# The last layer norm of a two-layer graph attention kernel: part of the squares on ScalarE, the output in two halves

## What was changed

In the last layer norm the row sum is handed to ScalarE as well as to VectorE. ScalarE computes, for three of the eight blocks (one instruction each, 64 columns), the square of (row sum - 64 y) and adds it up along the row; that is 64 x 64 times the square of the centred value. VectorE centres all eight blocks into another tile, squares five of them with the factor 64 x 64, and sums these. The variance is then scaled by 1/64^3 in place of 1/64. The final multiplication is cut into two halves of four blocks, and each half is sent by a DMA of its own.

```diff
--- before.py
+++ after.py
@@ -32,6 +32,7 @@
 FE = F + 1
 FP = F + 2
 BLOCKS = N // P
+ACT_BLOCKS = 3
 GROUPS = CORES
 GB = BLOCKS // GROUPS
 GN = GB * P
@@ -274,6 +275,7 @@
         half_summed, pair_summed = sem("half_summed"), sem("pair_summed")
         plus_scaled, sums_added = sem("plus_scaled"), sem("sums_added")
         squared, root_in, root_out = sem("squared"), sem("root_in"), sem("root_out")
+        total_made, squares_summed = sem("total_made"), sem("squares_summed")
         elu_in, elu_out, out_ready = sem("elu_in"), sem("elu_out"), sem("out_ready")
         block = ctx.enter_context(nc.Block())
 
@@ -541,9 +543,11 @@
         def _(sp):
             for loaded, (first, last) in zip(x_loaded, X_PARTS):
                 sp.dma_start(x_sb[:, first:last, :], x_rows[:, first:last, :]).then_inc(loaded, 16)
-            sp.wait_ge(out_ready, 1)
-            sp.dma_start(out, num[:, :, 0:F]).then_inc(out_sent, 16)
-            sp.wait_ge(out_sent, 16)
+            for half in range(2):
+                blocks = slice(half * HALF, (half + 1) * HALF)
+                sp.wait_ge(out_ready, half + 1)
+                sp.dma_start(out[:, blocks, :], num[:, blocks, 0:F]).then_inc(out_sent, 16)
+            sp.wait_ge(out_sent, 32)
 
         @block.tensor
         def _(pe):
@@ -840,6 +844,11 @@
             nc.scalar.activation(elu_exp, tmp[:, :, 0:F], ACT.Exp).then_inc(elu_out, 1)
 
             nc.scalar.activation(warm[:, :], ones[:, 0:1], ACT.Sqrt)
+            act.wait_ge(total_made, 1)
+            for b in range(ACT_BLOCKS):
+                ins = nc.scalar.activation(tmp[:, b, 0:F], num[:, b, 0:F], ACT.Square, bias=small[:, 0, b:b + 1],
+                                           scale=-float(F), accum_out=small[:, 4, b:b + 1])
+            ins.then_inc(squares_summed, 1)
             act.wait_ge(root_in, 1)
             nc.scalar.activation(small[:, 3, :], small[:, 2, :], ACT.Sqrt).then_inc(root_out, 1)
 
@@ -1292,15 +1301,22 @@
             link(stt(y, o, 0.0, rows_before(0), ALU.max, ALU.add))
             dve.wait_ge(elu_out, 1)
             link(stt(y, elu_exp, 1.0, y, ALU.min, ALU.add))
-            link(centre(y, y, whole))
-            link(tt(o, y, y, ALU.mult))
-            link(nc.vector.reduce_sum(small[:, 0, :], o, AX.X))
-            ts(small[:, 2, :], small[:, 0, :], 1.0 / F, EPS, ALU.mult, ALU.add).then_inc(root_in, 1)
+            nc.vector.reduce_sum(small[:, 0, :], y, AX.X).then_inc(total_made, 1)
+            dve.wait_ge(total_made, 1)
+            centred, others = stage[:, 0, :, 0:F], slice(ACT_BLOCKS, GB)
+            link(stt(centred, wide(small[:, 0, :], F), -1.0 / F, y, ALU.mult, ALU.add))
+            link(stt(o[:, others, :], centred[:, others, :], float(F * F), centred[:, others, :], ALU.mult, ALU.mult))
+            link(nc.vector.reduce_sum(small[:, 4, others], o[:, others, :], AX.X))
+            dve.wait_ge(squares_summed, 1)
+            ts(small[:, 2, :], small[:, 4, :], 1.0 / F ** 3, EPS, ALU.mult, ALU.add).then_inc(root_in, 1)
             dve.wait_ge(root_in, 1)
             dve.wait_ge(root_out, 1)
             link(nc.vector.reciprocal(small[:, 3, :], small[:, 3, :]))
             square_error(small[:, 3, :], small[:, 2, :], small[:, 4, :])
-            tt(y, y, wide(small[:, 3, :], F), ALU.mult).then_inc(out_ready, 1)
+            for half in range(2):
+                blocks = slice(half * HALF, (half + 1) * HALF)
+                tt(y[:, blocks, :], centred[:, blocks, :], wide(small[:, 3, blocks], F, blocks=HALF), ALU.mult)\
+                    .then_inc(out_ready, 1)
     return nc
 
 
```

## What the kernel has to compute

```python
def _layernorm(x, axis=-1, eps=1e-05):
    m = jnp.mean(x, axis=axis, keepdims=True)
    v = jnp.var(x, axis=axis, keepdims=True)
    return (x - m) / jnp.sqrt(v + eps)

# x: 8192 x 64 f32, adj: 8192 x 8192 of 0 and 1
def _L0_gnn_ref(h, adj, a):
    e = h @ a[:D, :] + (h @ a[D:, :]).T
    e = jnp.where(e > 0, e, 0.2 * e)
    attention = jax.nn.softmax(jnp.where(adj > 0, e, MASK_VAL), axis=1)
    return jax.nn.relu(attention @ h)

def _L1_gnn_ref(x, adj, W, a):
    h = x @ W
    e = leaky_relu((h @ a1)[:, None] + (h @ a2)[None, :], 0.01)
    attention = jax.nn.softmax(jnp.where(adj > 0, e, MASK_FILL), axis=1)
    return jax.nn.elu(attention @ h)

x = _layernorm(x + _L0_gnn_ref(x, adj, L0_gnn_a))
x = _layernorm(x + _L1_gnn_ref(x, adj, L1_gnn_W, L1_gnn_a))
```

## The kernel as it stood

| what | before |
|---|---|
| time, median of 3 runs (lowest to highest) | 857.83 us (857.31 to 859.21) |
| time of the profiled execution | 858.4 us |
| its span, slowest core (core 5) | 856.6 us |
| spans of the 8 cores | 852.9 to 856.6 us |
| busy PE / DVE / ACT / POOL | 84% / 75% / 78% / 19% |
| last matmul ends (core 5) | 843.0 us |
| output DMA issued (core 5) | 853.3 us |

### One profiled run, no edit

The page is one execution under the profiler, slowest core; times in us unless marked ns, Lnnn a source line. Parts: engine busy times, 40 slices in busy tenths (PEclk is TensorE's granted clock), DMA queues, the critical chain, the costliest instruction groups (busy, mean ns, idle before and its releaser), DMA issues.

```text
span 856.6 us, 21883 instructions; the slowest of 8 cores (852.9 to 856.6 us)
## 1 busy us (share of the span) xinstructions
PE 723.4 (84%) x9383; PEld 693.3 (81%) x9383; DVE 640.6 (75%) x1131; ACT 672.3 (78%) x788; POOL 162.9 (19%) x222
## 2 busy tenths in 40 slices
PE   2799898878788879999798879999888999977993
PEld 0688897778678779999687868999888999976993
DVE  5999967665764557976676567886589988857897
ACT  3877787766767679889777768889888899997952
POOL 4876301002101020102010020110201202011011
PEclk9899999999999999999999999999999999999997
DMA  8999999999999999999999999999999999999800
GB/s 147 85 86 84 85 85 85 84 86 84 85 86 86 85 84 87 86 85 86 87 86 85 87 85 85 85 86 86 85 87 86 87 85 86 84 88 81 75 4 12
DMA packets 21120, 71.00 MB, mean 83 GB/s; under 512 B 3616, under 2 KB 3744, under 8 KB 20896
## 3 DMA queue, kind: packets, MB, share of 16 engines
q0 software_dynamic: 19008, 67.12, 94.4%
q1 hardware_dynamic: 1472, 2.36, 0.9%
q10 hardware_dynamic: 544, 0.13, 0.1%
HBM read 270.66 MB, written 0.26 MB: 316 GB/s over the span
## 4 chain that ended last, share of the span: by engine, by line
DMA 50%; PE 24%; DVE 20%; issue 4%; POOL 1%; ACT 1%; DVEq 0%; SPq 0%; POOLq 0%; ACTq 0%
DMA adj_sb<-adj_t 48%; PE acc L602 23%; DVE minus_sb L870 5%; DVE plus_sb L877 5%; DMA x_sb<-x_rows 1%; DVE stage L918 1%; DVE stage L935 1%; DVE minus L884 1%; PE acc L646 1%; DVE stage L892 1%; DVE uv L1166 0%; DVE sums L925 0%; DVE adj_sb L877 0%; DVE stage L949 0%; ACT minus_sb L750 0%
## 5 line engine op out<-in xcount | busy, mean ns | idle before, releaser
L750 ACT ACTIVATE minus_sb<-u_rows,uv 128x1024 int8<-128x1024 f32 (+1 forms) x640 | 574.7, 969 | 94.9 <-PE acc L602 84.3
L602 PE MATMUL acc<-plus,plus_sb 128*128 128x195 bf16 x4480 | 435.5, 250 | 96.4 <-DVE plus_sb L877 83.7
L602 PEld LDWEIGHTS acc<-plus,plus_sb 128*128 128x128 fp8e4 x4480 | 382.2, 98 | 120.4 <-issue 115.0
L602 PE MATMUL acc<-minus,minus_sb 128*128 128x130 f16 x4544 | 312.7, 221 | 0.9 <-DVE stage L909 0.9
L602 PEld LDWEIGHTS acc<-minus,minus_sb 128*128 128x128 fp8e4 x4544 | 286.0, 98 | 1.5 <-DVE stage L909 1.1
L870 DVE TENSOR_TENSOR minus_sb<-minus_sb,adj_sb 128x1024 int16<-128x1024 int16 x224 | 159.6, 713 | 134.5 <-DMA adj_sb<-adj_t 101.7
L877 DVE TENSOR_TENSOR plus_sb<-adj_sb,minus_sb 128x1024 int16<-128x1024 int16 x224 | 155.4, 694 | 35.1 <-PE acc L602 13.3
L420 POOL DMA_DIRECT2D adj_sb<-adj_t x108 | 55.9, 518 | 575.6 <-DVE plus_sb L877 560.9
L750 ACT ACTIVATE minus_sb<-u_rows,other_uv 128x1024 int8<-128x1024 f32 x48 | 51.8, 1142 | 8.2 <-PE acc L602 5.5
L870 DVE TENSOR_TENSOR minus_sb<-minus_sb,own_adj 128x1024 int16<-128x1024 int16 x60 | 49.1, 825 | 6.0 <-ACT minus_sb L750 3.7
L877 DVE TENSOR_TENSOR plus_sb<-own_adj,minus_sb 128x1024 int16<-128x1024 int16 x56 | 40.6, 725 | 1.7 <-PE acc L602 0.6
(11 more groups left out here) (178 smaller groups left out, 395.1 us busy)
## 6 DMA issues: line engine op xcount, KB each, us to landing
adj_sb<-adj_t POOLq DMA_DIRECT2D x108, 512.0 KB, 33.7
own_adj<-adj_t POOLq DMA_DIRECT2D x16, 512.0 KB, 35.6
adj_sb<-adj_t POOLq DMA_DIRECT2D x8, 256.0 KB, 32.2
x_sb<-x_rows SPq DMA_DIRECT2D x1, 1024.0 KB, 12.5
x_sb<-x_rows SPq DMA_DIRECT2D x1, 768.0 KB, 7.8
x_sb<-x_rows SPq DMA_DIRECT2D x1, 256.0 KB, 5.1
out<-stage SPq DMA_DIRECT2D x1, 256.0 KB, 2.9
a_row<-a_row ACTq DMA_DIRECT2D x1, 64.0 KB, 5.7
```

The lines of the kernel that those rows point to most:

```text
L602: ins = nc.tensor.matmul(acc[:, bank + b // per_bank, place:place + cols], masks[:, j, column:column + P], parts[:, first + j, :, :].rearr ...
L750: ins = nc.scalar.activation(rows_view(t, minus_slot(t))[:, j, :], row, ACT.Sign, bias=v)
```

## A guess before measuring

The prediction took a serial chain of latencies to set the end, about 8 us of 857. Savings of 0.4 us (squares) and 0.4 us (output) summed to about 0.8 us, giving 857.0 us, range 855.6 to 858.7 us.

## Measured

Change in run time: -0.19%.

| what | before | after |
|---|---|---|
| time, median of 22 runs each | 858.18 us (855.70 to 860.05) | 856.95 us (854.12 to 859.57) |
| ratio to before, 95% interval | | 0.9981 (0.9972 to 0.9990) |
| span of the profiled execution, slowest core | 856.6 us | 853.6 us |
| spans of the 8 cores | 852.9 to 856.6 us | 849.8 to 853.6 us |
| slowest core: start of the row sum of the last layer norm | 848.32 us | 846.34 us |

The kernel became slightly faster: by 1.2 us in the medians, by 0.19% (0.10 to 0.28%) in the ratio, which is 1.6 us (0.9 to 2.4 us). The last two lines of the table are the stretch that the change touches; they are times of the profiled execution. In the first of them every core gained about 0.40 us, in the second the mean gain is 0.57 us, 0.97 us together (8.29 us from the row sum to the end before, 7.33 us after, with the rounding of the means).

The account below looks back on a forecast made before the run.

Parts of the forecast that it names:

- VectorE's saving: Last layer norm: squaring and summing five blocks in place of eight saves 0.20 us each, 0.40 us together.
- ScalarE beside it: Last layer norm: three squares on ScalarE take under 1.26 us plus row summing, finishing before VectorE's about 1.7 us.
- The strongest way to slower: Squares on ScalarE: root's table doesn't serve them, two more 1.28 us loads, about 859.5 us; slower by over 0.2%: 0.13.
- The output: Last multiplication and send in halves: only half the data left for the second issue; net gain about 0.3 to 0.5 us.
- the second half is ready later: Last multiplication: cut in two, it takes 0.89 us instead of 0.69, so the second half is ready 0.20 us later.
- the wait behind the first issue: Output send: the second issue may wait some 0.1 us for the first one's 0.61 us.
- The two multiplications: End of the last layer norm: two of about 0.43 us each, 0.89 us with the gap instead of 0.69.

## Looking back

### Why the prediction was right, and where a step of it was off

**The outcome and its cause.** The kernel went from 858.18 to 856.95 us, ratio 0.9981 (0.9972 to 0.9990), where 857.0 us was forecast. That the two agree to 0.05 us is in part luck: the forecast took 0.8 us off the 857.83 us of three runs, and the median of the kernel before over 22 runs is 858.18 us. The gain was 0.97 us in the traces and 1.2 us in the medians, both more than the 0.8. The forecast gave a chance of 0.69 to a change within 0.2%, and the measured 0.19% is at the edge of that. The cause is the serial chain from the row sum of the last layer norm to the end, which became 0.97 us shorter in the mean of the 8 cores: 0.40 us by squaring and summing only five of eight blocks on VectorE, and 0.57 us by sending the output in two halves. Both were measured by themselves: with the squares divided alone the stretch from the row sum to the last multiplication took 3.85 instead of 4.25 us, and with the halves alone the stretch from the last multiplication to the end took 3.46 instead of 4.05 us.

**VectorE's saving.** It was forecast as 0.20 us for each of the two operations that shrink from 512 to 320 columns. Both took 0.69 us and now take 0.49 us. Right to the hundredth.

**ScalarE beside it.** Three squares on ScalarE were bounded by 1.26 us plus an unknown for the sum along the row, and were to be done before VectorE, which needs 1.7 us. A square of 64 columns took 0.33 to 0.35 us, and each is followed by a read of the accumulator of 0.18 us that overlaps the squares on either side: 0.33 us a block, 1.1 us for three. That the two run side by side and VectorE ends last was right: VectorE ended 0.63 us later. With six blocks on ScalarE the bound turns round: VectorE then stood idle for 0.87 us until ScalarE's sums were there, and the 0.40 us were lost.

**The strongest way to slower.** Two more table loads of 1.28 us on ScalarE were named as what could eat the whole gain. There was none; the square was served by the set loaded for the root. The one load of that stretch took 1.28 us before and after, as the Trainium skill (ScalarE: Activation LUTs, section "What ACT_TABLE_LOAD costs") has it with about 1283 ns.

**The output: the step that was off.** The gain of sending the output in two halves was forecast at 0.3 to 0.5 us, and it measured 0.57. The reason given was that only half the data is left for the second send, which saves 0.6 us of transfer, less 0.2 us because the second half is ready later and 0.1 us for the wait behind the first issue. These terms give 0.3 to 0.4 us; no term stands for the 0.5. And that isn't what happens. The bytes of both halves flow at 215 GB/s in one piece, as long as those of one send, so no transfer time is saved. The end is set by when the first half starts. Nor did the second half's readiness cost anything: with both halves ready at the first issue the rest took 3.00 us, and with the second half multiplied behind the first it took 3.01 us. The start moved by two terms. The first half is issued 0.27 us sooner (0.45 instead of 0.72 us after the multiplication starts); the prediction named this but reckoned the end by the second half. And its first byte comes about 0.9 us after the issue begins instead of 1.2 (the prediction had read 1.1 from slices of 0.175 us). With the send alone cut in two behind one whole multiplication, the stretch to the end took 3.72 instead of 4.05 us: this second term alone is worth 0.33 us, and it was missing from the prediction. The two multiplications were also priced too high, at 0.89 us; they overlap and took 0.76. So a saving that doesn't exist stood in for one that was left out, and that the sum of this step came as near as it did is luck.

**The 3 us between the two profiled spans.** The slowest core's span fell from 856.6 to 853.6 us. Read alone this would suggest three times the effect. About 2 us of them lie ahead of the last layer norm, which the change doesn't touch: the slowest core began its row sum at 848.32 us before and at 846.34 us after. The other kernels had their slowest core there at 849.78 us (squares divided alone), 850.45 us (halves alone), 848.01 us (send cut alone) and 847.72 us (six blocks on ScalarE). All six share the instructions ahead of it, and the cores of one execution differ by as much: by 3.7 us before and by 11.3 us with the halves alone. A steadier measure is the span averaged over the 8 cores and over many timed executions. It is 854.01 us before (23 executions, taken with the experiments) and 852.84 us with the change (22 executions), 1.17 us less, with a 95% interval of 0.8 to 1.6 us that is estimated from the scatter of the executions. That holds the 0.97 us of the traces and excludes the 3 us. By the same measure the halves alone gain 0.77 us (0.2 to 1.3) and the squares alone 0.49 us (-0.1 to 1.0), where the traces have 0.59 and 0.40. A gain ahead of the last layer norm isn't seen; one of a few tenths of a us can't be excluded. The timed ratio of the slowest core, 0.9 to 2.4 us, holds 0.97 us too, but near its lower end, and each part's own interval there (0.9989 to 1.0015, and 0.9981 to 1.0003) is wider than the part.

### What to carry to other kernels

The operations of a serial tail could be priced from its rows almost exactly, by a fixed cost and a slope per column, but 1 us of 857 is below what a few timed runs can show. Measure the stretch in the trace on all cores, and don't compare the spans of single executions; the mean span of all cores over many executions scatters less than the slowest core. When a result is sent in pieces on one queue, ask first when the first byte can leave: here the rest followed without a gap, as the second piece was issued well before the first had flowed. When work is divided between two engines, the sum helps only up to the point where the second engine becomes the last, so compute both sides.

### What the runs showed of the hardware

- The size of a send counts before its first byte. One send of 256 KB (1,040 packets) moved its first bytes 1.22 us after the issue instruction began, the first of two sends of 128 KB after 0.90 us (means of 8 cores). The issue instruction itself took 0.61 us for 256 KB and 0.40 us for the first 128 KB, a difference of 0.21 us beside the 0.32 us. Whether the bytes wait for the end of that instruction isn't shown by any run here, nor where the other 0.1 us comes from.
- The Trainium skill (DMA: Bandwidth & Descriptors, section "Specifications") gives a first-byte latency of about 0.6 us for sends from SyncE's path. Counted from the end of the issue instruction, the traces here have 0.61 us for 256 KB and 0.50 us for 128 KB, near it; counted from its start they have 1.22 and 0.90 us, and that is what a chain pays.
- Two sends of 128 KB issued 0.44 us apart (0.95 us for both issues, less 0.51 us of the second) on the same queue flowed without a dip, at 215 GB/s with rows of 256 bytes.
- A sum along the row on ScalarE adds an instruction of its own, which takes 0.18 to 0.19 us. In a row of squares it overlaps its neighbours: a block of 64 columns came every 0.33 to 0.35 us, the duration of the square itself. Only behind the last square does some 0.09 us of it show.
- Two multiplications of 256 columns with no wait between them took 0.76 us, 0.42 us each: the second began 0.34 us after the first. Where one operation of VectorE waits for the one before it, it begins 0.03 us after its end; behind ScalarE it began 0.10 us after ScalarE's end.
